# A transformer layer in one kernel: feed-forward products merged in fp32r on high and low parts, norms of q in fp32r, q and k0 of the next sequence moved into the step before

## The chip, the cores and the metric

The kernel runs on one core of one Trainium2 chip. It is written by hand for the core's engines: TensorE (PE in the profile; PEld is its weight load), VectorE (DVE), ScalarE (ACT), GpSimd (POOL) and SyncE (SP, which issues the stores). Each engine has its own list of instructions and works it off in order; engines wait for each other by semaphores that count up. The metric is the device time of one execution in microseconds. TensorE alone writes PSUM, a memory of eight banks in which products accumulate.

## What is computed

16 sequences of 512 tokens go through one layer of width 256. A table row is gathered for each token and a bias added (this is `h`). Then

```
xn = layernorm(h)
q, k, v = xn @ Wq, xn @ Wk, xn @ Wv          # 16 heads of 16
beta = sigmoid(xn @ Wb + bb)                 # one per token and head
q, k = q / |q|, k / |k|                      # per head
out = ((q @ k.T) * beta * tril) @ v          # linear attention, no softmax
h = h + out @ Wo
y = layernorm(h)
base = y @ base_W.T + base_b
shared = (y @ shared_A.T) @ shared_B.T       # rank 16
gate = top 2 of softmax(y @ router_W.T + router_b), made to sum to 1
routed = sum over 6 experts of gate_e * (y @ A_e.T) @ B_e.T   # rank 16 each
h = h + base + shared + routed
```

## The kernel before

**Pipeline.** `steps` runs every engine through 19 steps. In one step four sequences are in work, one per stage: `n` is gathered and normed, `a` gets q, k, v and their norms (the front stage), `b` its attention, `c` its feed-forward part. n = a + 1 = b + 2 = c + 3. Thirteen steps have all four stages; two of these stand in the loop's body. Within a step, each engine's order is written out in its own `run(n, a, b, c)`. A sequence is 4 tiles (t) of 128 tokens; a width of 256 is 2 halves (m or k) of 128.

**Front.** `n_x` turns xn on TensorE, `turned_out` copies it to `xT_high` (fp32r, a rounded fp32) and `x_low` keeps the remainder in `xT_low`. `a_qk` makes one half of q or k as three fp32r products, high x high, low x high and high x low, each over two k: six matmuls of 512 columns. `a_v` does the same for v and the beta logits of a tile, six matmuls of 272 columns. `a_k` turns k back to token order. `a_norm` sums q squared per head by an fp32 product with `headmask` (L872). All these products go through two PSUM banks in turn, in the order of the list FRONT; a bank is free when ScalarE (`take_q`, `take_kT`, `take_k`, `take_v`) or VectorE (`clamp_q`) has read it.

**Attention.** `b_kv` makes k times v per tile; `state_out` masks and adds them up to a running state (L596, L601). For each tile `b_scores` writes all four score banks (L893), VectorE's `mask` multiplies each by the causal mask (L578, four of 128x512), `b_heads` multiplies by v and, from tile 1 on, adds q times state. It waits for the tile's masks, for `kv_out` at tile 0 and for the previous tile's h2 from tile 1 on. `attn_out` scales by the norm of q, `b_project` multiplies by Wo (L947), `residual1` adds h (`h2_ready`) and takes the statistics of the second layernorm. The scores of the next tile wait for all masks of this one.

**Feed-forward.** `norm_2` makes yn, two tiles on POOL and two on ScalarE. `c_y` turns it, `take_y` copies it to yT (fp32), `c_lowrank` multiplies by all A and the router (118 columns, L967) into the bank `cps`. `gate_a`, `gate_rank`, `gate_b`, `gate_c` on VectorE rank the experts and scale the low-rank result to `aw` (ScalarE supplies the exponential in between). `c_turn` turns aw, ScalarE copies it, `c_low` (L992) multiplies by all B and adds to the base product `c_base` (L986), which stands in the score banks since the masks of tile 3 are done. `residual2` adds it to h2 and the next step's `b_scores(0)` waits for that (`out_ready`). An fp32 matmul appears as two records in the profile.

The only lines that matter for the order of TensorE around the change:

```
c_base(b, c, 0); n_x(n, a, 0); c_base(b, c, 1); n_x(n, a, 1); b_project(b, 3)
c_turn(c); c_base(b, c, 2); c_base(b, c, 3); c_low(c, t) for all t
# next step: a_qk q0, b_scores 0, a_qk q1, a_qk k0, b_kv, c_y 0, b_heads 0
```

Of the kernel before, what the change touches and what calls it, by code (L numbers as in the profile page):

```python
# [7 lines left out]
F32R = mybir.dt.float32r  # L8
# [18 lines left out]
E = 6  # L27
# [3 lines left out]
BR = AR + 1  # L31
VZ = 48
# [8 lines left out]
FRONT = ["q0", "q1", "k0", "k1", "t0", "t1", "t2", "t3", "v0", "v1", "v2", "v3", "n0", "n1"]  # L41
# [26 lines left out]


def adds_bias_early(seq):  # L70

    return isinstance(seq.number, int) and seq.number < 2
# [36 lines left out]
def build(nc, tokens, table, tok_bias, w_q, w_k, w_vb, bb, w_o, w_base, w_ar, w_b, router_b,  # L109
# [3 lines left out]
    with ExitStack() as ctx:  # L113
# [18 lines left out]
        wbase = sb("wbase", [P, KH, D])  # L132
        war = sb("war", [P, KH, NR])
# [4 lines left out]
        headmask = sb("headmask", [P, P])  # L138
        quadmask = sb("quadmask", [P, HALF])
# [5 lines left out]
        rows = sb("rows", [P, T, D])  # L145
# [15 lines left out]
        rq = [sb(f"rq{i}", [P, KH, L]) for i in range(2)]  # L161
        ksq = sb("ksq", [P, T, D])
# [26 lines left out]
        yT = sb("yT", [P, KH, L])  # L189
# [16 lines left out]
        score = [ps(f"score{i}", [P, KH, 2, P]) for i in range(GROUPS)]  # L206
# [17 lines left out]
        yn_ready = sem("yn_ready")  # L224
        pad_set = sem("pad_set")
        vz_ready = sem("vz_ready")
        q_halved = sem("q_halved")
        x_low_ready = sem("x_low_ready")
# [7 lines left out]
        cps_ready = sem("cps_ready")  # L236
        ffn_ready = sem("ffn_ready")
# [7 lines left out]
        rstd1_ready = sem("rstd1_ready")  # L245
        qln_done = sem("qln_done")
# [6 lines left out]
        yn_ready_act = sem("yn_ready_act")  # L253
# [5 lines left out]
        w_split = sem("w_split")  # L259
        wvb_high_ready = sem("wvb_high_ready")  # L260
# [15 lines left out]
        nmr2_ready = sem("nmr2_ready")  # L276
        gating = sem("gating")
# [6 lines left out]

        def ffn_bank(t):

            return score[t][:].rearrange("p k e l -> p (k e l)")[:, 0:D]
# [7 lines left out]
                 (wbase[:], w_base.rearrange("(k p) m -> p k m", p=P)),  # L295
                 (war[:], w_ar.rearrange("(k p) m -> p k m", p=P)), (wb[:], w_b),
# [4 lines left out]
        with nc.Block() as block:  # L301
# [25 lines left out]
            def _(pool):  # L327
                def gather(n):

                    nc.gpsimd.tensor_copy(idx[:], idx_all[:, bass.ds(n * T, T)]).then_inc(idx_copied, 1)  # L330
                    pool.wait_ge(idx_copied, n + 1)
# [16 lines left out]
                def halve_q(a, m):  # L348
# [764 lines left out]
```

## Time and profile before

| | |
|---|---|
| time, median of 3 runs | 642.25 us (640.26 to 642.42) |
| profiled execution | 640.2 us, its span 638.4 us |
| TensorE, VectorE, ScalarE, POOL busy | 92%, 72%, 44%, 35% |
| granted TensorE clock, mean | 0.995 of full |
| mean of VectorE instructions, ns | residual add 417, statistics 427, `knorm_v` 1209 + 195, beta logits 215, `x_low` 692, `beta_of` 184 + 553, v_factor 225, `attn_out` 420 |
| four transposes on TensorE, in the chain | 0.44 us |

The span is the time from the first instruction to the last. A mean of one instruction holds some 0.07 us in which the next one already runs. Matmul ends are modelled; where TensorE is loaded, the distance between starts is the better measure.

### The profile page before, as it was taken

To read this page: it belongs to the slowest core of one execution; us is meant where nothing else is said; L and a number is where in the kernel's file an instruction comes from. 1 tells how busy PE (TensorE), PEld (TensorE's weight loads), DVE (VectorE), ACT (ScalarE), POOL (GpSimd) and SP (SyncE) were. 2 spreads that over 40 slices of the span, in tenths; PEclk is the share of its full clock that TensorE was granted. 3 is DMA by queue.
4 is the path that set the end of the run, shared out by engine and by line. 5 is a ranking of instruction groups with operands and counts; after the bars stand their busy time and mean duration, and the time that the engine had idled before them with its cause. 6 is when DMAs were issued, how large, how long until landed. Compare 5 with 4: busy or idle time off the path is not lost.

```text
span 638.4 us, 16604 instructions
## 1 busy us (share of the span) xinstructions
PE 589.8 (92%) x6016; PEld 460.8 (72%) x6016; DVE 459.3 (72%) x1183; ACT 284.0 (44%) x689; POOL 225.0 (35%) x336
## 2 busy tenths in 40 slices
PE   0689899999999999999999999999999999999786
PEld 0467677777778777777777777787777778777564
DVE  2268778786868768686877869686786968667753
ACT  0563635445453534546353453645345454534011
POOL 4435352616143252604325260532526062201000
PEclk9989999999999999999999999999999999999989
DMA  5101010202010020201002020200102020000101
GB/s 157 34 1 35 2 35 2 68 2 67 2 50 16 0 66 0 66 0 58 8 4 62 0 66 0 66 0 31 34 0 66 0 66 0 34 1 1 35 2 66
DMA packets 14782, 19.16 MB, mean 30 GB/s; under 512 B 2610, under 2 KB 12707, under 8 KB 14755
## 3 DMA queue, kind: packets, MB, share of 16 engines
q1 hardware_dynamic: 11682, 10.40, 4.8%
q0 software_dynamic: 3072, 8.39, 4.7%
q8 instruction: 18, 0.29, 0.2%
q14 instruction: 10, 0.07, 0.0%
HBM read 10.39 MB, written 8.39 MB: 29 GB/s over the span
## 4 chain that ended last, share of the span: by engine, by line
PE 87%; DVE 6%; issue 3%; DMA 2%; ACT 2%; POOL 1%; POOLq 0%; DVEq 0%; ACTq 0%
PE front L850 14%; PE score L893 11%; PE attn L936 10%; PE score L986 8%; PE attn L947 8%; PE front L864 8%; PE cps L967 5%; PE attn L930 5%; PE front L872 5%; PE score L992 4%; PE front L835 2%; PE front L880 2%; PE attn L907 2%; DMA rows<-table_in,idx 1%; DVE state L596 1%
## 5 line engine op out<-in xcount | busy, mean ns | idle before, releaser
L578 DVE TENSOR_TENSOR probs<-score,causal 128x512 f32<-128x512 f32 x256 | 158.9, 683 | 47.6 <-PE score L893 47.5
L395 POOL TENSOR_TENSOR vz<-vraw,vscale 128x256 f32<-128x256 f32 x64 | 37.7, 622 | 123.1 <-DVE vscale L706 123.1
L936 PE MATMUL attn<-probs,vz 128*32 128x128 f32 x2048 | 70.0, 278 | 4.7 <-DVE state L596 4.7
L893 PE MATMUL score<-qeo,kT 32*128 32x256 f32 x1024 | 73.3, 400 | 0.6 <-issue 0.6
L334 POOL DMA_INDIRECT rows<-table_in,idx x64 | 62.4, 976 | 27.8 <-POOL idx L330 13.1
L365 POOL TENSOR_SCALAR xn<-rows,rstd,nmr 128x256 f32<-128x256 f32 x32 | 17.4, 552 | 149.3 <-DVE nmr L718 140.7
L947 PE MATMUL attn<-wo,attnT 128*128 128x256 f32 x256 | 65.9, 380 | 0.0
L936 PEld LDWEIGHTS attn<-probs,vz 128*32 128x32 f32 x2048 | 53.0, 110 | 16.5 <-issue 16.4
L986 PE MATMUL score<-wbase,yT 128*128 128x256 f32 x256 | 63.2, 382 | 0.0
L893 PEld LDWEIGHTS score<-qeo,kT 32*128 32x128 f32 x1024 | 46.3, 184 | 17.3 <-issue 15.9
L441 ACT ACTIVATE ksq<-front 128x256 f32<-128x256 f32 x64 | 24.6, 385 | 68.5 <-PE front L880 68.5
L986 PEld LDWEIGHTS score<-wbase,yT 128*128 128x128 f32 x256 | 46.6, 192 | 11.5 <-issue 7.1
L403 POOL TENSOR_SCALAR yn<-h,rstd,nmr 128x256 f32<-128x256 f32 x32 | 17.5, 558 | 85.1 <-DVE nmr L718 85.1
L947 PEld LDWEIGHTS attn<-wo,attnT 128*128 128x128 f32 x256 | 44.0, 190 | 3.8 <-DVE attnT L589 0.3
L353 POOL TENSOR_SCALAR qeo<-qT,halves 128x512 f32<-128x512 f32 x64 | 45.0, 716 | 4.3 <-ACT qT L415 3.7
L864 PE MATMUL front<-wvb_high,xT_high 128*128 128x272 f32 x128 | 45.0, 352 | 0.3 <-ACT ktok L415 0.2
L415 ACT ACTIVATE kT<-front 128x512 f32<-128x512 f32 x32 | 19.1, 598 | 57.3 <-PE front L850 57.3
L930 PE MATMUL attn<-qT,state 64*64 64x128 f32 x384 | 31.7, 282 | 11.4 <-issue 9.6
L930 PEld LDWEIGHTS attn<-qT,state 64*64 64x64 f32 x384 | 20.4, 132 | 29.0 <-issue 27.7
L712 DVE TENSOR_TENSOR xT_low<-front,xT_high 128x512 fp32r<-128x512 f32 x32 | 22.1, 692 | 25.3 <-ACT xT_high L463 25.1
L835 PE MATMUL front<-ident,xn 128*128 128x128 f32 x128 | 20.4, 284 | 20.8 <-POOL xn L365 19.3
L383 POOL TENSOR_TENSOR rows<-rows,bias_tok 128x256 f32<-128x256 f32 x56 | 39.1, 723 | 0.0
(100 smaller groups left out, 1225.3 us busy)
## 6 DMA issues: line engine op xcount, KB each, us to landing
result<-h SPq DMA_DIRECT2D x15, 512.0 KB, 2.8
rows<-table_in,idx POOLq DMA_INDIRECT x64, 2.8
result<-h SPq DMA_DIRECT2D x4, 128.0 KB, 1.8
vraw<-w_vb_in SPq DMA_DIRECT2D x1, 272.0 KB
ksq<-w_q_in SPq DMA_DIRECT2D x1, 256.0 KB, 3.4
ksq<-w_k_in SPq DMA_DIRECT2D x1, 256.0 KB, 4.2
wo<-w_o_in SPq DMA_DIRECT2D x1, 256.0 KB
wbase<-w_base_in SPq DMA_DIRECT2D x1, 256.0 KB
```

The source lines that it names most:

```text
L334: nc.gpsimd.indirect_dma_start(out=rows[:, t, :], out_offset=None, in_=table, in_offset=bass.IndirectOffsetOnAxis(ap=idx[:, t:t + 1], axis=0),
L353: last = nc.gpsimd.tensor_scalar(qeo[a.parity][:, m, :, e, :], qT[a.parity][:, m, :].rearrange("p (t l) -> p t l", t=T), halves[:, e:e + 1 ...
L383: nc.gpsimd.tensor_tensor(rows[:, t, :], rows[:, t, :], bias_tok[:], ALU.add).then_inc(rows_ready, 1)
L395: nc.gpsimd.tensor_tensor(v_heads(vz[a.parity], t, 0, PAIRS), v3, s3, ALU.mult) \
L578: nc.vector.tensor_tensor(probs[t % 2][:, g].rearrange("p m e l -> p (m e) l"), score[g][:].rearrange("p m e l -> p (m e) l"), causal[:].u ...
L850: mm = nc.tensor.matmul(dst[:], w[w_part][:, k, m * P:m * P + P], x[:, k, :], start=(k == 0 and i == 0), stop=(k == KH - 1 and i == len(pr ...
L864: mm = nc.tensor.matmul(dst[:, 0:D + H], x[:, k, t * P:t * P + P], wvb[w_part][:, k, :], start=(k == 0 and i == 0), stop=(k == KH - 1 and ...
L893: mm = nc.tensor.matmul(score[g][:, m].rearrange("p e l -> p (e l)"), kT[b.parity][rows_, m, t * P:t * P + P], qeo[b.parity][rows_, m, t]. ...
L930: nc.tensor.matmul(oT[rows_, m, :], state[rows_, t - 1, m, :], qT[b.parity][rows_, m, t * P:t * P + P], start=(m == 0), stop=False, skip_g ...
L936: mm = nc.tensor.matmul(oT[GP * g:GP * g + GP, m, :], vz[b.parity][:, t, 4 * m + g, DH * odd:DH * odd + 2 * DH], probs[t % 2][:, g, m, odd ...
L947: mm = nc.tensor.matmul(tok, attnT[t % 2][:, m, :], wo[:, m, :], start=(m == 0), stop=(m == KH - 1))
L986: nc.tensor.matmul(ffn_bank(t), yT[:, k, t * P:t * P + P], wbase[:, k, :], start=(k == 0), stop=False)
```

## The change

The weights of base, low-rank and router products become one matrix `wff` of 374 columns (FF = 256 + 118), split once by `split_ffn` into a high and a low fp32r part. y is split the same way: `take_y` writes `yT_high` and VectorE's new `y_low` the remainder. `c_ff` makes the merged product of a tile with three fp32r matmuls for each half, into the tile's score bank (now one tensor `score` of four banks). gate_a reads the logits and gate_c the low-rank part from there. `a_norm` becomes two fp32r products, on `qsq_high` (ScalarE, `square_high`) and `qsq_low` (POOL, `square_low`). All four yn tiles are made on ScalarE. `rows` has two buffers, so `gather(n)` waits for the h of an older sequence, and the copy `keep_h` is done one stage later. POOL adds the bias for every sequence but the first. The FRONT list has the norms before v.

The orders within a step become:

- TensorE: b_kv, b_scores 0, a_qk k1, c_y 0, a_k 0 and 1, b_heads 0, b_scores 1, a_k 2 and 3, b_project 0, a_norm 0 and 1, c_y 1, b_heads 1, b_scores 2, b_project 1, a_v 0 to 2, b_heads 2, b_scores 3, b_project 2, a_v 3, n_x 0, c_ff 0, n_x 1, c_ff 1 to 3, b_heads 3, q0 of n, b_project 3, q1 of n, c_turn, k0 of n, c_low 0 to 3.
- VectorE: mask 0, state_out, y_low 0, attn_out 0, mask 1, residual1 0, clamp_q 0 and 1, attn_out 1, y_low 1, mask 2, residual1 1, stats_1, attn_out 2, shift of n, mask 3, residual1 2, knorm_v, beta_logits, x_low 0 and 1, beta_of, v_factor, gate_a, gate_rank, attn_out 3, gate_b, gate_c, residual1 3, var_2, shift of b, residual2 0 to 3.
- ScalarE: square_high 0 and 1, take_kT 1, take_y 0, take_k 0 to 3, take_y 1, norm_q 0 and 1, take_v 0 to 2, rstd_1, norm_1, take_v 3, turned_out 0 and 1, norm_k, exp_beta, keep_h, exp_logits, take_q 0 and 1 of n, take_aw, rstd_2, take_kT 0 of n, norm_2.
- POOL: gather, square_low 0 and 1, add_bias, halve_q 0 and 1, norm_1, scale_v.

```diff
-FRONT = ["q0", "q1", "k0", "k1", "t0", "t1", "t2", "t3", "v0", "v1", "v2", "v3", "n0", "n1"]
+FRONT = ["q0", "q1", "k0", "k1", "t0", "t1", "t2", "t3", "n0", "n1", "v0", "v1", "v2", "v3"]
...
+                def square_low(a, m):
+                    pool.wait_ge(qsq_high_ready, a.at(KH, m + 1))
+                    nc.gpsimd.tensor_tensor(qsq_low[:, m, :], rq[a.parity][:, m, :], qsq_high[:, m, :],
+                                            ALU.subtract).then_inc(qsq_low_ready, 1)
...
+                def add_bias(n):
+                    pool.wait_ge(gathered, n.at(16 * T, 16 * T))
+                    for t in range(T):
+                        nc.gpsimd.tensor_tensor(rows[n.parity][:, t, :], rows[n.parity][:, t, :], bias_tok[:],
+                                                ALU.add).then_inc(rows_ready, 1)
...
+                def square_high(a, m):
+                    act.wait_ge(qsq_ready, a.at(KH, m + 1))
+                    nc.scalar.activation(qsq_high[:, m, :], rq[a.parity][:, m, :], ACT.Copy) \
+                        .then_inc(qsq_high_ready, 1)
...
+                    nc.scalar.activation(yT_high[:, k, :], cps[:, 0:L], ACT.Copy).then_inc(cps_out, 1)
...
-                    wait_for(act, cps_ready, b.at(4, -2))
-                    for t in range(T // 2, T):
+                    wait_for(act, cps_ready, b.at(3, -1))
+                    for t in range(T):
                         nc.scalar.activation(yn[:, t, :], h2[b.parity][:, t, :], ACT.Identity,
                                              bias=nmr2[:, t:t + 1], scale=rstd2[:, t:t + 1]) \
-                            .then_inc(yn_ready_act, 1)
+                            .then_inc(yn_ready, 1)
...
+                        nc.scalar.activation(h[a.parity][:, t, :], rows[a.parity][:, t, :], ACT.Copy) \
+                            .then_inc(h_ready, 1)
...
+                def y_low(c, k):
+                    dve.wait_ge(cps_out, c.at(3, k + 1))
+                    nc.vector.tensor_tensor(yT_low[:, k, :], cps[:], yT_high[:, k, :], ALU.subtract) \
+                        .then_inc(y_low_ready, 1)
+                def split_ffn():
+                    nc.vector.tensor_copy(wff[0][:], wff_raw[:]).then_inc(wff_high_ready, 1)
+                    dve.wait_ge(wff_high_ready, 1)
+                    nc.vector.tensor_tensor(wff[1][:], wff_raw[:], wff[0][:], ALU.subtract).then_inc(wff_split, 1)
...
+                    if n:
+                        x_low(n, 0)
+                        x_low(n, 1)
                     if a:
                         beta_of(a)
                         v_factor(a)
-                        clamp_q(a, 1)
-                    if n:
-                        x_low(n, 0)
-                        x_low(n, 1)
+                    if c:
+                        gate_a(c)
+                        gate_rank(c)
+                    if b:
+                        attn_out(b, 3)
+                    if c:
+                        gate_b(c)
+                        gate_c(c)
                     if b:
                         residual1(b, 3)
                         var_2(b)
                     if c:
                         for t in range(T):
                             residual2(c, t)
+                    if a and is_first(a):
+                        split_ffn()
...
-                    pe.wait_ge(front_out, a.at(NFA, FRONT_ACT.index(f"q{m}") + 1))
-                    nc.tensor.matmul(dst[:], headmask[:], rq[a.parity][:, m, :],
-                                     start=True, stop=True).then_inc(front_ready, 1)
+                    if is_first(a):
+                        pe.wait_ge(headmask_turned, 1)
+                    pe.wait_ge(qsq_high_ready, a.at(KH, m + 1))
+                    nc.tensor.matmul(dst[:], headmask_r[:], qsq_high[:, m, :], start=True, stop=False)
+                    pe.wait_ge(qsq_low_ready, a.at(KH, m + 1))
+                    nc.tensor.matmul(dst[:], headmask_r[:], qsq_low[:, m, :],
+                                     start=False, stop=True).then_inc(front_ready, 1)
...
-                def c_lowrank(c, tiles):
-                    pe.wait_ge(cps_out, c.at(3, 2))
-                    for t in tiles:
-                        for k in range(KH):
-                            mm = nc.tensor.matmul(cps[:, t * NR:t * NR + NR], yT[:, k, t * P:t * P + P], war[:, k, :],
-                                                  start=(k == 0), stop=(k == KH - 1))
-                    if t == T - 1:
-                        mm.then_inc(cps_ready, 1)
                 def c_turn(c):
+                    pe.wait_ge(y_low_ready, c.at(KH, KH))
                     pe.wait_ge(gating, c.at(GATE_STEPS, GATE_STEPS))
                     for t in range(T):
                         mm = nc.tensor.transpose(cps[0:BR, t * P:t * P + P], aw[:, t, :], ident[:])
                     mm.then_inc(cps_ready, 1)
-                def c_base(b, c, t):
+                def c_ff(b, c, t):
+                    if is_first(c):
+                        pe.wait_ge(wff_split, 1)
+                    pe.wait_ge(y_low_ready, c.at(KH, KH))
                     if b:
                         pe.wait_ge(masked, b.at(T * GROUPS, GROUPS * (T - 1) + t + 1))
                     else:
                         pe.wait_ge(out_ready, c.at(T, t + 1 - T))
                     for k in range(KH):
-                        nc.tensor.matmul(ffn_bank(t), yT[:, k, t * P:t * P + P], wbase[:, k, :],
-                                         start=(k == 0), stop=False)
+                        for i, (y, w_part) in enumerate(((yT_high, 0), (yT_high, 1), (yT_low, 0))):
+                            mm = nc.tensor.matmul(ffn[:, t, 0:FF], y[:, k, t * P:t * P + P], wff[w_part][:, k, :],
+                                                  start=(k == 0 and i == 0), stop=(k == KH - 1 and i == 2))
+                    mm.then_inc(ff_ready, 1)
                 def c_low(c, t):
                     pe.wait_ge(cps_out, c.at(3, 3))
-                    nc.tensor.matmul(ffn_bank(t), awT[:, t * P:t * P + P], wb[:], start=False, stop=True) \
-                        .then_inc(ffn_ready, 1)
+                    nc.tensor.matmul(ffn_bank(t), awT[:, t * P:t * P + P], wb[:], start=False, stop=True,
+                                     skip_group_check=True).then_inc(ffn_ready, 1)
```

## Rows read from the trace of the kernel before

**Rows 1.** The page, part 1: busy us, share of the span, instructions.
```profile
PE 589.8 (92%) x6016; PEld 460.8 (72%) x6016; DVE 459.3 (72%) x1183; ACT 284.0 (44%) x689; POOL 225.0 (35%) x336
```

**Rows 2.** Windows view, thirteen full steps: length, then busy us and instructions by engine.
```profile
73.40:554.00 480.60, 471.06 (x4888) 370.60 (x4888) 368.96 (x955) 231.79 (x566) 184.17 (x275) 1.00 0.09 28
```

**Rows 3.** Chain in order of time, one step: start us, us, what.
```profile
289.22 0.86 PE score L986 x4
...
322.03 0.86 PE front L872 x2
322.89 0.45 issue
...
325.01 1.06 PE front L872 x2
326.06 0.86 PE score L986 x4
...
335.89 2.99 PE front L850 x12
338.89 0.87 PE attn L907 x24
...
345.74 0.89 PE cps L967 x8
...
349.52 1.08 PE cps L967 x8
```

**Rows 4.** Timeline of TensorE: start us, us, line, operation, count, [idle before <-releaser].
```profile
282.80 0.29 PE L864 MATMUL front<-wvb_low,xT_high 128*128 128x272 f32 x1
...
283.29 0.29 PE L864 MATMUL front<-wvb_high,xT_low 128*128 128x272 f32 x1
...
299.52 0.63 PE L850 MATMUL front<-xT_high,wq_low 128*128 128x512 f32 x2
299.99 0.63 PE L850 MATMUL front<-xT_low,wq_high 128*128 128x512 f32 x2
...
340.49 1.08 PE L936 MATMUL attn<-probs,vz 128*32 128x128 f32 x32 [0.16 <-DVE state L596]
```

**Rows 5.** Timeline of VectorE in the last steps, same columns.
```profile
594.79 0.55 DVE L596 TENSOR_TENSOR state<-attn,quadmask 128x384 f32<-128x384 f32 x1
595.37 0.62 DVE L601 TENSOR_TENSOR state<-state 128x128 f32<-128x128 f32 x2
...
597.65 2.48 DVE L578 TENSOR_TENSOR probs<-score,causal 128x512 f32<-128x512 f32 x4 [0.61 <-PE score L893]
600.05 0.41 DVE L611 TENSOR_TENSOR h<-attn,h 128x256 f32<-128x256 f32 x1
...
627.69 0.18 DVE L633 TENSOR_TENSOR logit<-cps,brouter 128x24 f32<-128x24 f32 x1 [4.09 <-PE cps L967]
...
630.81 0.62 DVE L682 TENSOR_TENSOR aw<-cps,gate 128x448 f32<-128x448 f32 x1
```

**Rows 6.** Timeline of TensorE in the last steps, same columns.
```profile
595.48 1.08 PE L936 MATMUL attn<-probs,vz 128*32 128x128 f32 x32 [1.65 <-DVE state L596]
596.49 1.15 PE L893 MATMUL score<-qeo,kT 32*128 32x256 f32 x16
...
600.73 0.65 PE L930 MATMUL attn<-qT,state 64*64 64x128 f32 x8 [0.67 <-DVE h L611]
...
614.08 1.94 PE L936 MATMUL attn<-probs,vz 128*32 128x128 f32 x32
```

**Rows 7.** Timeline of ScalarE, the copy of k1.
```profile
344.26 0.60 ACT L415 ACTIVATE kT<-front 128x512 f32<-128x512 f32 x1 [3.30 <-PE front L850]
```

**Rows 8.** Timeline of VectorE in a full step, the state adds.
```profile
340.37 1.45 DVE L601 TENSOR_TENSOR state<-state 128x128 f32<-128x128 f32 x2
```

**Rows 9.** Groups view of POOL: busy us, mean ns, idle before and releaser.
```profile
L383 POOL TENSOR_TENSOR rows<-rows,bias_tok 128x256 f32<-128x256 f32 x56 | 39.1, 723 | 0.0
L395 POOL TENSOR_TENSOR vz<-vraw,vscale 128x256 f32<-128x256 f32 x64 | 37.7, 622 | 123.1 <-DVE vscale L706 123.1
```

More of the change, by code:

```diff
@@ L131, in build @@
         wo = sb("wo", [P, KH, D])
-        wbase = sb("wbase", [P, KH, D])
-        war = sb("war", [P, KH, NR])
+        wff_raw = sb("wff_raw", [P, KH, FF])
+        wff = [sb(f"wff_{part}", [P, KH, FF], F32R) for part in ("high", "low")]
         wb = sb("wb", [BR, D])
@@ L144, in build @@
         idx = sb("idx", [P, T], U32)
-        rows = sb("rows", [P, T, D])
+        rows = [sb(f"rows{i}", [P, T, D]) for i in range(2)]
         h = [sb(f"h{i}", [P, T, D]) for i in range(2)]
@@ L205, in build @@
         front = [ps(f"front{i}", [P, L]) for i in range(2)]
-        score = [ps(f"score{i}", [P, KH, 2, P]) for i in range(GROUPS)]
+        score = ps("score", [P, GROUPS, KH, 2, P])
         attn = ps("attn", [P, L])
@@ L334, in gather @@
                         nc.gpsimd.indirect_dma_start(
-                            out=rows[:, t, :], out_offset=None, in_=table,
+                            out=rows[n.parity][:, t, :], out_offset=None, in_=table,
                             in_offset=bass.IndirectOffsetOnAxis(ap=idx[:, t:t + 1], axis=0),
@@ L378, in run @@
                         halve_q(a, 1)
-                    if n and not adds_bias_early(n):
-                        pool.wait_ge(gathered, n.at(16 * T, 16 * T))
-                        for t in range(T):
-                            nc.gpsimd.tensor_tensor(rows[:, t, :], rows[:, t, :], bias_tok[:],
-                                                    ALU.add).then_inc(rows_ready, 1)
                     if n:
@@ L523, in run @@
                     if a:
-                        take_kT(a, 1)
+                        for t in range(T):
+                            take_k(a, t)
                     if c:
@@ L548, in run @@
                         turned_out(n, 1)
+                    if a:
+                        norm_k(a)
+                        exp_beta(a)
+                        keep_h(a)
                     if c:
-                        act.wait_ge(cps_ready, c.at(4, 4))
-                        nc.scalar.activation(awT[:], cps[0:BR, :], ACT.Copy).then_inc(cps_out, 1)
-                    if a:
-                        norm_q(a, 1)
+                        exp_logits(c)
+                    if n:
+                        take_q(n, 0)
+                        take_q(n, 1)
+                    if c:
+                        take_aw(c)
                     if b:
@@ L765, in run @@
                         residual1(b, 0)
+                    if a:
+                        clamp_q(a, 0)
+                        clamp_q(a, 1)
+                    if b:
+                        attn_out(b, 1)
+                    if c:
+                        y_low(c, 1)
+                    if b:
+                        mask(b, 2)
+                        residual1(b, 1)
                     if n:
```

252 lines of the change are left out of this document (120 added, 132 removed).

## Prediction

> **What bounds the kernel now.** I read the page first: TensorE is busy 92% of the span, VectorE 72% [rows 1]. A busy share alone settles nothing for pipelined matmuls, so next came the windows view over thirteen steps in which all four stages run: 480.60 us, of which VectorE works 368.96 [rows 2]. One piece that comes back in the chain (the first `c_base`, at 289.22 and at 326.06) puts a step at 36.84 [rows 3]; thirteen make 478.9, the other 1.6 is a start-up wait. Then that chain over one step [rows 3]. The reader should see TensorE's pieces touch each other, with two waits: 0.45 before head product 3 [rows 3] and 0.16 behind the state mask [rows 4]. A product's modelled end holds some 0.2 of drain that the next one hides, so from start to start these are 0.6 and 0.4, 1.0 a step. What leaves TensorE leaves the step, as long as nobody else becomes late. VectorE idles 480.60 - 368.96 = 111.6 us, 8.6 a step.
>
> **What goes.** A tile of `c_base` takes 0.86, four take 3.46. The low-rank product takes 0.89 + 1.08 = 1.97, the two fp32 norm products 0.86 + 1.06 = 1.92 [rows 3]. Together 7.35 us a step.
>
> **What comes.** The merged product is 24 fp32r matmuls of 374 columns, a width that no row has. At 512 columns two fp32r matmuls start 0.47 after the two before them, 0.235 each. At 272 columns four starts take 0.49, 0.1225 each [rows 4]. That is 0.00047 us a column between them, so 374 columns cost 0.170 and 24 cost 4.1. The norms become four fp32r matmuls of 512 columns, 0.94. A group that follows fp32 work pays about 0.1 more: twelve matmuls should take 2.82 and took 2.99 [rows 3]. Four tiles and two norms: 0.4. That is 5.4 a step, between 5.0 and 5.8. TensorE's work falls by 7.35 - 5.4 = 1.95 (1.55 to 2.35), from 36.84 - 1.0 = 35.8 to 33.9.
>
> The Trainium skill ("TensorE: Matmul & The Clock Gate", section "Back-to-back issue gap") gives columns / 2.4 + 2.5 ns for a warm matmul: 158 ns here, 3.8 us for 24, a step shorter by 0.3. The 272-column rows lie above it (122.5 ns against 116), so the sum goes by the rows.
>
> **New waits at the step's front.** Let TensorE begin a step at 0. The order is now kv, scores 0, k1, `c_y(0)`, two k tiles turned, heads 0. Ahead of the heads stand 0.87 + 1.08 + 1.50 + 0.44 + 0.44 = 4.33 us [rows 3] (scores are 1.15 long and 1.08 where another follows; for the turns see the table). Before, two q products and k0 lay in there as well. VectorE needs longer than 4.33. In the last steps, where nothing else covers this loop, the masks start 1.16 after the scores, residual 0 comes 2.40 after the masks' start, the state mask runs 0.55 and heads 0 start 0.14 behind it [rows 5, 6]. So masks 2.03 to 4.43, state to 4.99, heads 0 at 5.14: a wait of 0.8. Another candidate ends sooner: k1 ends at 3.45, ScalarE's copy of it takes 0.60 [rows 7], and the turns can go at 4.4 and end at 4.9.
>
> Heads 0 end at 6.15 (1.01 [rows 6]). VectorE does the two state adds, 1.43 [rows 8], the new `y_low(0)` (512 columns out of PSUM like a mask, four of which take 2.48 [rows 5], so 0.62) and attn_out(0) 0.4. At 7.45 it starts the masks, whose scores are there since 7.31; they end at 9.85, the residual add takes 0.41 and heads 1 follow 0.23 later [rows 5, 6], at 10.5. TensorE has scores 1.08, two turns 0.44, projection 0.86, norms 1.0 and `c_y(1)` 0.44, and stands at 10.0: a wait of 0.5. By the same round heads 2 could go at 16.1; TensorE with heads 1, scores, projection and three v products arrives at 16.6. Before heads 3 it has 4 us of `c_ff`, so the old wait of 0.6 goes. New waits 1.3, old ones 1.0.
>
> **The gate chain in the tail.** It lay in the middle of the step. Now it starts when `c_ff(3)` ends, and the turn of aw waits for its last operation. From logit to aw it takes 630.81 + 0.62 - 627.69 = 3.74 [rows 5], with attn_out(3) in it 4.14. TensorE covers it with heads 3 at 1.59, q0 1.49, projection 0.86 and q1 1.45 of the next sequence, 5.4. Slack 5.4 - 4.14 - 0.15 = 1.1, so I price it at nothing; without the cover it is 4.3 a step. VectorE must be free when `c_ff(3)` ends, about 26.2. Mask 3 ends at 21.8; then come a residual pair, `knorm_v`, the beta logits, two `x_low` and `beta_of` with v_factor, 0.8 + 1.4 + 0.15 + 1.25 + 0.95 by the table, to 26.4. That is a tie, and 0.2 of the slack may go. q0 has its `x_low` by 25.4 and wants it at 27.8.
>
> **Other queues.** ScalarE now does take_q(n), take_aw, rstd_2, take_kT(n, 0) and then all four yn tiles, until about 1.5 into the next step; behind them wait only `square_high` and k1's copy, and `c_y(0)` wants yn at 3.5. It gains 2.4 us a step on 231.79 / 13 = 17.8 [rows 2]. POOL loses two yn tiles and gains two `square_low`. No row has a 512-wide tensor_tensor there; the 256-wide ones took 0.62 and 0.72 [rows 9], so 0.62 to 1.45 each, and I take 1.45. They run from 2.1 to 5.0, with the gather's issue done before; the norms want them at 8.5. The cover is 3.5 us and the cost nothing; past it each us passes on to heads 1. The gather has a `rows` buffer of its own and waits for an older h. SP's stores stay. VectorE works 28.4 + 1.3 = 29.7 of a step.
>
> **Sum.** A step: 33.9 + 1.3 = 35.2. Thirteen: 457.6 against 480.6, -23.0. Head of the program: the same products in the same order, one norm pair of 1 us less and an earlier second gather, against 1.6 of splitting w_ff on VectorE: -1 (-3 to 0.5). Tail: step 14 has no next sequence, so no q covers the gates: +0.5. The last step runs turns, low parts, merged product, gates and aw's turn one after the other; 3.9 us of base and low-rank products no longer lie beside or ahead of the 3.74, while two more copy-and-subtract hops and 4.1 us of product come in: about +3. The clock fell between pieces there before, a 1.08 us head product taking 1.94 [rows 6]; a longer stretch of that is +1. Together +4 to +5, I take 4.5 (2 to 8). Span 638.4 - 23.0 - 1 + 4.5 = 618.9. The profiled execution took 640.2, 1.8 over its span and 2.05 under the median of the runs: 622.8, said as 623.
>
> **Rivals.**
> (a) TensorE hardly waits. Step 33.9, span 638.4 - 39.9 + 3.5 = 602, time 606; with half of the waits, 614. Against it: the score, mask, head round shows 5.2 from heads 0 to heads 1 with TensorE unloaded [rows 6], so it is the data's own length.
> (b) The gate chain eats its slack. It now runs while POOL scales v, four tensor_tensor of 0.62 [rows 9] that v_factor releases directly ahead of gate_a. Two state adds took 0.62 with POOL idle [rows 5] and 1.43 beside POOL's halving [rows 8], 0.4 more for each operation on two SBUF tiles. Gate_a and gate_rank have four of these: +1.6, less 0.9 of slack, is 0.7 a step, so 623 + 9 = 632. For it: the chain was never beside POOL before. Against: the scaling is over when the chain is half through.
> The Trainium skill ("SBUF — State Buffer", section "Who interferes with whom") calls the port pair that VectorE and GpSimd share an exclusive lock. Its reading of the diagram extends that to a VectorE operation with two SBUF inputs against a GpSimd one that reads SBUF; the state adds agree.
> (c) Slower. VectorE reaches gate_a long after `c_ff(3)`, as `beta_of` waits for ScalarE's exp behind turned_out and norm_k, and x_low for n_x. The place is the turn of aw. It decides from 1.1 + 1.6 = 2.7 us a step on; 4 us late makes the step 38.1 and the time 661. Against: by the walk the exp is there at 24.7.
> (d) No change: the front waits are twice mine and the tail at its upper bound, step 36.5, 643.
> That fp32r gives nothing at 374 columns is excluded by 272 and 512.
>
> **Chances.** My forecast 0.55, with its own range 617 to 628; (a) 0.15, (b) 0.17, (c) 0.07, (d) 0.06. The wide range reaches half into (a) and past (b), 611 to 636, and leaves out 0.18. Faster by over 0.5%, about what a measurement of this kernel can tell from no change, means under 639: 0.88. Same 0.05, slower 0.07.
>
> **What would show it.** Right: a step of about 35.2; merged matmuls 0.17 apart; waits of some 0.8 before heads 0 (released by the state mask) and 0.5 before heads 1 (by h2); the turn of aw without idle time in full steps and with 2 us or more of it in the last; `square_low` ready before the norms ask. Wrong: TensorE idle before aw's turn or the norms in every step, VectorE busy for 95% of a step, a merged product over 5 us a step, or a granted clock under 1.00 in full steps.

## The result, and the profile after

The changed kernel takes 635.29 us (median of 6 runs, 629.3 to 636.92) against 642.34 (640.26 to 644.49): ratio 0.9889, 95% interval 0.9845 to 0.9933. It is faster, and the time lies within the wide range, but the gain is 7 us where 19 were forecast. The forecast was wrong in size by more than a factor of two. The profiled execution took 629.3 us, span 627.3, granted clock 0.986; the other runs had 0.970 to 0.978 (0.970 is a seventh run of 637.56 us that the median leaves out).

The page's part 1 and the first line of its chain, of the changed kernel. Against [rows 1], VectorE rose from 72% to 78% of the span and TensorE fell by 2 points; a quarter of the chain is VectorE's now, where it was 6%.

```profile
PE 567.0 (90%) x5888; PEld 452.1 (72%) x5888; DVE 491.8 (78%) x1214; ACT 314.4 (50%) x753; POOL 256.2 (41%) x340
...
PE 65%; DVE 24%; issue 6%; ACT 2%; DMA 1%; POOL 1%; DVEq 0%; POOLq 0%; ACTq 0%
```

Windows view of the changed kernel: the thirteen full steps (from one kv product to the one thirteen steps later), then the last three steps one by one. The columns are those of [rows 2].

```profile
77.86:538.48 460.62, 449.58 (x4785) 361.19 (x4785) 395.63 (x975) 255.86 (x616) 206.64 (x272) 1.00 0.09 29
538.48:572.25 33.77, 29.62 (x343) 23.68 (x342) 27.36 (x65) 14.46 (x37) 8.06 (x10) 1.00 0.05 16
572.25:603.67 31.42, 23.22 (x301) 18.03 (x301) 22.32 (x57) 4.42 (x11) 0.00 (x0) 1.00 0.06 19
603.67:627.30 23.63, 13.37 (x45) 10.87 (x43) 7.14 (x22) 2.89 (x6) 0.00 (x0) 0.71 0.13 44
```

And the last three steps of the kernel before, cut at its q0, at its scores and at its first turn of y:

```profile
554.24:591.25 37.01, 35.72 (x370) 27.76 (x369) 25.31 (x64) 15.29 (x37) 6.88 (x12) 1.00 0.05 15
591.25:622.98 31.73, 25.41 (x308) 19.84 (x309) 20.47 (x53) 3.61 (x8) 1.09 (x2) 0.95 0.05 18
622.98:638.40 15.42, 9.19 (x53) 7.38 (x51) 5.75 (x20) 2.02 (x4) 0.00 (x0) 1.00 0.19 68
```

The reader should see three things. The full steps took 480.60 [rows 2] and take 460.62. Step 14 was 37.01, of which some 4.4 are q0, q1 and k0, which the change moved ahead; so 32.6 has become 33.77, and step 15 went from 31.73 to 31.42. (The window of [rows 2] ends at 554.00 and q0 starts at 554.24; these 0.24 us belong to the tail below.) The last step went from 15.42 to 23.63, and its granted clock (third number from the right) from 1.00 to 0.71.

Timeline of TensorE of the changed kernel in a full step (start us, us, line, operation, count, idle before and who ended it):

```profile
330.65 0.66 PE L934 MATMUL front<-ident,kT 128*128 128x128 f32 x4 [0.25 <-ACT kT L431]
331.49 1.08 PE L990 MATMUL attn<-probs,vz 128*32 128x128 f32 x32 [0.18 <-DVE state L627]
...
335.88 0.60 PE L1013 MATMUL cps<-ident,yn 128*128 128x128 f32 x4
336.58 0.65 PE L984 MATMUL attn<-qT,state 64*64 64x128 f32 x8
...
350.15 0.34 PE L1035 MATMUL score<-wff_low,yT_high 128*128 128x374 f32 x1
350.33 0.34 PE L1035 MATMUL score<-wff_high,yT_low 128*128 128x374 f32 x1
...
354.76 0.62 PE L900 MATMUL front<-xT_low,wq_high 128*128 128x512 f32 x2
355.68 1.13 PE L1001 MATMUL attn<-wo,attnT 128*128 128x256 f32 x4 [0.29 <-DVE attnT L620]
...
358.04 0.60 PE L1021 MATMUL cps<-ident,aw 128*113 128x128 f32 x4
```

The walk is there in its order: the turns of k wait for ScalarE's copy, heads 0 for the state mask, heads 1 (336.58) come 5.1 after heads 0. They start 0.70 after the turn of y ahead of them, which is 0.44 long in a chain: a wait of 0.3 where 0.5 was reckoned. Merged matmuls start 0.17 to 0.18 apart. The turn of aw (358.04) has no idle time, but projection 3 (355.68) waits 0.29 for attn_out, which stands inside the gate chain. That chain on VectorE, same columns:

```profile
352.24 0.18 DVE L664 TENSOR_TENSOR logit<-score,brouter 128x24 f32<-128x24 f32 x1
...
352.67 0.47 DVE L669 TENSOR_TENSOR lsub<-logit,lmax 128x24 f32<-128x24 f32 x1
353.07 0.94 DVE L672 TENSOR_TENSOR above<-logit 128x144 f32<-128x144 f32 x2
354.04 0.76 DVE L682 TENSOR_TENSOR above<-above,order 128x288 f32<-128x288 f32 x1
...
355.21 0.42 DVE L620 SCALAR_TENSOR_TENSOR attnT<-attn,rq 128x256 f32<-128x256 f32 x1
...
356.58 0.62 DVE L712 TENSOR_TENSOR aw<-score,gate 128x448 f32<-128x448 f32 x1
```

From logit to aw it takes 356.58 + 0.62 - 352.24 = 4.96 with attn_out (355.21) in it, where 4.14 was reckoned from [rows 5]. POOL scales v at that moment:

```profile
352.48 2.80 POOL L400 TENSOR_TENSOR vz<-vraw,vscale 128x256 f32<-128x256 f32 x4 [5.80 <-DVE vscale L736]
```

And the last step, TensorE:

```profile
608.89 0.52 PE L1035 MATMUL score<-wff_low,yT_high 128*128 128x374 f32 x1
609.20 0.51 PE L1035 MATMUL score<-wff_high,yT_low 128*128 128x374 f32 x1
...
614.34 0.33 PE L1035 MATMUL score<-wff_low,yT_high 128*128 128x374 f32 x1
614.51 0.33 PE L1035 MATMUL score<-wff_high,yT_low 128*128 128x374 f32 x1
...
619.28 1.17 PE L1021 MATMUL cps<-ident,aw 128*113 128x128 f32 x4 [3.93 <-DVE aw L712]
621.13 3.57 PE L1042 MATMUL score<-wb,awT 113*128 113x256 f32 x8 [0.69 <-ACT awT L484]
```

The merged matmuls run 0.31 apart, and 0.17 apart only for the last quarter, from 614.16 on. aw's turn waits 3.93 for the gates and runs at half the clock again, and the eight records of c_low take 3.57 where they take 1.99 in a full step. A piece of TensorE's work that ran at half the clock is called cold from here on.

### The profile page after: what moved, and what is told of

It reads as the page before. It is cut to its first block, busy times and chain, and to the rows that moved or that the text cites. A ratio compares the mean times of both kernels' runs of the same rounds, so it can differ in the third digit from the quotient of the medians.

```text
span 627.3 us, 16492 instructions
## 1 busy us (share of the span) xinstructions
PE 567.0 (90%) x5888; PEld 452.1 (72%) x5888; DVE 491.8 (78%) x1214; ACT 314.4 (50%) x753; POOL 256.2 (41%) x340
## 4 chain that ended last, share of the span: by engine, by line
PE 65%; DVE 24%; issue 6%; ACT 2%; DMA 1%; POOL 1%; DVEq 0%; POOLq 0%; ACTq 0%
PE score L947 11%; DVE probs L609 9%; PE front L900 8%; PE attn L1001 8%; PE attn L990 8%; PE front L914 7%; PE score L1035 6%; PE score L1042 5%; PE attn L984 3%; DVE above L672 2%; PE attn L961 2%; DVE above L682 2%; DVE kn L720 2%; PE front L934 1%; PE cps L1021 1%
## 5 line engine op out<-in xcount | busy, mean ns | idle before, releaser
L400 POOL TENSOR_TENSOR vz<-vraw,vscale 128x256 f32<-128x256 f32 x64 | 44.8, 730 | 102.7 <-DVE vscale L736 99.1
L1001 PE MATMUL attn<-wo,attnT 128*128 128x256 f32 x256 | 70.9, 399 | 7.1 <-DVE attnT L620 7.1
L372 POOL TENSOR_TENSOR qsq_low<-rq,qsq_high 128x512 fp32r<-128x512 f32 x32 | 40.4, 1284 | 39.7 <-ACT qsq_high L469 39.6
L431 ACT ACTIVATE vraw<-front 128x272 f32<-128x272 f32 x64 | 25.4, 397 | 46.0 <-PE front L914 45.9
L1035 PE MATMUL score<-wff_high,yT_high 128*128 128x374 f32 x128 | 46.4, 363 | 1.4 <-DVE yT_low L748 1.4
L463 ACT ACTIVATE rq<-front 128x512 f32<-128x512 f32 x32 | 19.1, 597 | 55.7 <-DVE attnT L620 30.1
L1035 PE MATMUL score<-wff_high,yT_low 128*128 128x374 f32 x128 | 43.8, 342 | 0.0
L1035 PE MATMUL score<-wff_low,yT_high 128*128 128x374 f32 x128 | 43.7, 341 | 0.0
L389 POOL TENSOR_TENSOR rows<-rows,bias_tok 128x256 f32<-128x256 f32 x60 | 43.1, 747 | 0.0
L914 PE MATMUL front<-wvb_high,xT_low 128*128 128x272 f32 x128 | 37.3, 291 | 0.0
```

Of the source, the lines that this page charges most:

```text
L372: nc.gpsimd.tensor_tensor(qsq_low[:, m, :], rq[a.parity][:, m, :], qsq_high[:, m, :], ALU.subtract).then_inc(qsq_low_ready, 1)
L389: nc.gpsimd.tensor_tensor(rows[n.parity][:, t, :], rows[n.parity][:, t, :], bias_tok[:], ALU.add).then_inc(rows_ready, 1)
L400: nc.gpsimd.tensor_tensor(v_heads(vz[a.parity], t, 0, PAIRS), v3, s3, ALU.mult) \
L914: mm = nc.tensor.matmul(dst[:, 0:D + H], x[:, k, t * P:t * P + P], wvb[w_part][:, k, :], start=(k == 0 and i == 0), stop=(k == KH - 1 and ...
L1001: mm = nc.tensor.matmul(tok, attnT[t % 2][:, m, :], wo[:, m, :], start=(m == 0), stop=(m == KH - 1))
L1035: mm = nc.tensor.matmul(ffn[:, t, 0:FF], y[:, k, t * P:t * P + P], wff[w_part][:, k, :], start=(k == 0 and i == 0), stop=(k == KH - 1 and ...
```

## The experiments

Eleven runs followed. Each was compared with runs of the kernel before on its own chip, and three chips were used, so differences between runs are taken from these ratios where both have one. The changed kernel without an edit (r5) is the reference.

| run | edit | time, us | ratio to before (95%) | full step, us |
|---|---|---|---|---|
| r1 | changed kernel again, one run | 631.17 | | 35.35 |
| r5 | changed kernel again | 634.07 | 0.9915 (0.9889 to 0.9940) | 35.36 |
| r2 | idle time of the last steps filled | 626.43 | 0.9778 (0.9741 to 0.9814) | 35.35 |
| r3 | v scaled after gate_rank | 626.97 | 0.9794 (0.9759 to 0.9829) | 34.92 |
| r4 | q0 and q1 behind the turn of aw | 664.69 | 1.0361 (1.0316 to 1.0406) | 37.51 |
| r6 | r2 and r3 together | 621.96 | 0.9709 (0.9688 to 0.9731) | 34.94 |
| r7 | norms in fp32 | 642.79 | 1.0030 (1.0002 to 1.0058) | 36.03 |
| r8 | merged product in fp32 | 644.65 | 1.0061 (1.0029 to 1.0092) | 36.19 |
| r9 | kernel before, last two steps filled | 638.97 | 0.9972 (0.9948 to 0.9995) | 36.87 |
| r10 | r7 and r8 together | 652.51 | 1.0183 (1.0149 to 1.0216) | 36.87 |
| r11 | r6, and TensorE busy while it waits for the first rows | 617.93 | 0.9632 (0.9596 to 0.9669) | 34.94 |

A full step is the distance of the kv products of steps 2 and 14, divided by 12; in r4 it is that of two neighbours. After the result, theory 1 was that the missing gain lies in a tail that runs at half the clock. Theory 2 was that the new front waits let the clock fall in full steps too. Rival (b) of the prediction, POOL beside the gate chain, was the third.

**Unchanged, r1 and r5.**

> The changed kernel once more, unchanged, to see where the granted clock falls in an ordinary execution (the profiled one had 0.986 and 629.3 us, the other runs 0.970 to 0.978 and about 635). Theory 1 (the tail is cold): full steps stay at 35.35 us and clock 1.00; the loss of clock beyond the profiled one lies in the last two steps after 572 us. Theory 2 (the clock falls within full steps too, at the new waits at a step's front): one or more of the thirteen full steps is longer than 35.4 us at a clock under 1.00.

> The changed kernel unchanged, beside the three below on one chip, as their reference and for its granted clock in six executions. If the clock is what separates its ordinary executions (635 us) from the profiled one (629.3), span and clock go together over the runs: about 0.5 us for each 0.001 of clock, and the profile shows the low clock after the last full step, not in the full ones.

The full steps are the same in both, at clock 1.00. Both profiles show one more cold piece than the profiled execution had: head product 0 of step 15. Here it is in the first profile of the changed kernel, then in r1:

```profile
577.36 1.08 PE L990 MATMUL attn<-probs,vz 128*32 128x128 f32 x32 [2.52 <-DVE state L627]
```

```profile
577.33 1.94 PE L990 MATMUL attn<-probs,vz 128*32 128x128 f32 x32 [2.52 <-DVE state L627]
```

The same kernel waits the same 2.52 us, and the product is cold in one execution and not in the other. Windows view of r1, step 15 and the last step:

```profile
572.23:606.64 34.41, 26.21 (x302) 20.09 (x301) 22.29 (x57) 4.42 (x11) 0.00 (x0) 0.90 0.05 16
606.64:629.10 22.46, 12.19 (x45) 9.48 (x43) 7.13 (x22) 2.89 (x6) 0.00 (x0) 0.75 0.14 47
```

The span follows the clock over r5's six runs, and over the 23 runs of the kernel before:

```
r5:      clock 0.970  0.978  0.978  0.981  0.981  0.986     span 635.5  631.7  632.3  630.6  632.8  628.8
before:  clock 0.987 (2 runs) 643.0 and 643.2;  0.992 to 0.995 (15 runs) 637.8 to 641.1;  1.000 (6 runs) 636.1 to 637.2
```

That is 0.4 to 0.5 us for each 0.001. Theory 1 holds and theory 2 falls for the executions that were profiled (clock 0.986); for those at 0.970 to 0.981 see "Still open".

**The last steps filled, r2, and the control, r9.**

```diff
+                def fill(k):
+                    for i in range(k):
+                        nc.tensor.matmul(front[0][:], ident[:], wo[:].rearrange("p k m -> p (k m)"),
+                                         start=True, stop=True)
...
+                        if not a:
+                            fill(3)
                         b_heads(b, 0)
...
+                        if not b:
+                            fill(4)
                         c_turn(c)
```

> The changed kernel with idle TensorE time in the last three steps filled: fp32 products of 0.86 us into a front bank that nobody reads (1 before projection 3 and 1 after the turn of aw when there is no n; 3, 2, 2 before heads 0, 1, 2 when there is no a; in the last step 2 before and 2 after the second turn of y and 4 before the turn of aw). Nothing else is changed. If the last step is long because its products run at half the clock (24 merged products took 6.8 us there against 4.2 in a full step, c_low 3.57 against 1.99), the last step falls from 23.6 us by 4 to 5, at clock 1.00, and the time by 4 to 8 us against the changed kernel (ratio to the kernel before 0.98 or less). If its length is the chain of waits alone, nothing comes back and the fillers cost up to 2 us.

> Control: the kernel before, with the same kind of fillers in its last two steps (2, 1, 1, 3 before heads 0 to 3, 1 and 1 around the second turn of y, 2 before the turn of aw). Its mean clock is 0.995, so if the fillers only restore the clock it gains little, 0 to 2 us. If they gain it the same 8 us as the changed kernel, the clock says nothing about the change.

r2 is 0.0137 of the kernel before under r5, 8.8 us, with intervals of 0.0025 and 0.0036 on the two ratios: somewhat more than the 4 to 8 expected. The last step of its profile:

```profile
607.35:626.70 19.35, 15.82 (x63) 9.94 (x61) 7.13 (x22) 2.88 (x6) 0.00 (x0) 0.98 0.16 54
```

19.35 at 0.98, against 22.46 at 0.75 and 23.63 at 0.71. So 3.1 to 4.3 of the last step's growth was clock (4 to 5 were expected), and 3.9 (19.35 less 15.42) is the chain's own length. The runs of r2 had 0.991 to 1.000, at 1.000 a span of 623.3. Its profiled execution, at 0.991, still had cold pieces ahead of the last step: step 14 took 35.35 at 0.95, and the first full step began 2.1 later than in the changed kernel (79.93 against 77.86), with the clock at 0.81 between 30 and 48 us. So the 8.8 us are read from the runs; this one profile, of r2's slowest run, shows only the part in the last step. The control gained 0.0028 (ratio 0.9972), 1.8 us, at a median clock of 1.000: the kernel before had little to get back. The fillers returned much time only to the kernel in which the change had opened waits; the two kernels differ in that by some 7 us.

**v scaled later, r3.**

```diff
                     pool.wait_ge(knorm, a.at(KNORM_STEPS, KNORM_STEPS))
+                    if c:
+                        pool.wait_ge(gating, c.at(GATE_STEPS, 6))
```

> The changed kernel, but POOL scales v only after gate_rank (one more wait). In the changed kernel the chain from logit to aw takes 4.96 us in a full step and 4.15 in a step without POOL. If POOL beside it stretches the operations on two SBUF tiles, the chain returns to about 4.15, projection 3 no longer waits 0.2 to 0.3, a step is 35.15 instead of 35.35 and the time 2 to 3 us less. If it is the semaphores' own length, nothing changes in the chain.

VectorE and POOL of r3:

```profile
349.31 0.18 DVE L671 TENSOR_TENSOR lsub<-logit,lmax 128x24 f32<-128x24 f32 x1
349.41 0.52 DVE L674 TENSOR_TENSOR above<-logit 128x144 f32<-128x144 f32 x2
349.96 0.46 DVE L684 TENSOR_TENSOR above<-above,order 128x288 f32<-128x288 f32 x1
...
350.82 0.41 DVE L622 SCALAR_TENSOR_TENSOR attnT<-attn,rq 128x256 f32<-128x256 f32 x1
351.15 0.58 DVE L697 SCALAR_TENSOR_TENSOR esel<-rank,elog 128x24 f32<-128x24 f32 x1
```

```profile
351.07 2.36 POOL L402 TENSOR_TENSOR vz<-vraw,vscale 128x256 f32<-128x256 f32 x4 [7.78 <-DVE rank L689]
```

lsub took 0.47 beside POOL and takes 0.18; the two comparisons 0.94 and 0.52; the multiplication by `order` 0.76 and 0.46. From logit (348.88 here) to the end of attn_out it takes 2.35, where it took 3.39. Part of the stretch has moved to the operations behind attn_out (esel 0.58, 0.17 in the changed kernel), and the turn of aw does not wait for them. Waits of TensorE in eleven full steps (in total, times, longest), first of the changed kernel, then of r3:

```profile
PE attn L1001 <- DVE attnT L620: 2.8, 11, 0.3
```

```profile
PE attn L992 <- DVE state L629: 2.0, 11, 0.2
PE attn L986 <- DVE h L645: 1.2, 6, 0.2
```

The wait of projection 3 is gone. TensorE of r3 there:

```profile
351.40 0.62 PE L902 MATMUL front<-xT_low,wq_high 128*128 128x512 f32 x2
351.86 1.02 PE L1003 MATMUL attn<-wo,attnT 128*128 128x256 f32 x4
```

From q0's last pair to projection 3 it is 0.46, and was 0.92 (354.76 to 355.68). The step fell by 0.43, twice what was expected, as the expectation took the visible wait of 0.2 to 0.3 and left out the drain of 0.2 that the prediction itself adds from start to start. 13 times 0.43 is 5.6 of the 7.7 us by which r3's ratio lies under r5's. Rival (b)'s mechanism is shown; its size was 0.4 a step and not 0.7. This is what the Trainium skill states ("SBUF — State Buffer", section "Who interferes with whom") of a VectorE instruction with two SBUF inputs against a GpSimd instruction that reads SBUF. The trace agrees, at 0.2 to 0.4 us an operation.

**The cover taken away, r4.**

```diff
-                        a_qk(n, "q", wq, 0)
                     if b:
                         b_project(b, 3)
-                    if n:
-                        a_qk(n, "q", wq, 1)
                     if c:
                         c_turn(c)
                     if n:
+                        a_qk(n, "q", wq, 0)
+                        a_qk(n, "q", wq, 1)
                         a_qk(n, "k", wk, 0)
```

> The changed kernel with q0 and q1 of the next sequence behind the turn of aw instead of in front of it (ScalarE's take_aw ahead of take_q to match). This takes the cover of the gate chain away. By the walk heads 3 end at 354.6 in the step where aw is ready at 357.2, with projection 3 in between: a wait of about 2.6 us a step before the turn, less what the copy of aw no longer costs: step 37.5 to 38, time about 30 us above the changed kernel, 3% above the kernel before. If the gates are not what the moved q products cover, the step stays near 35.4.

```profile
344.55 1.13 PE L1001 MATMUL attn<-wo,attnT 128*128 128x256 f32 x4 [1.78 <-DVE attnT L620]
346.13 0.69 PE L1021 MATMUL cps<-ident,aw 128*113 128x128 f32 x4 [0.46 <-DVE aw L712]
...
352.79 0.92 PE L961 MATMUL attn<-vz,ktok 128*64 128x64 f32 x24
...
390.30 0.92 PE L961 MATMUL attn<-vz,ktok 128*64 128x64 f32 x24
```

The step is 37.51, 2.2 above the changed kernel. The wait stands where the gates are: 1.78 before projection 3 and 0.46 before the turn. The q products moved here do cover the chain, and without them the change is a loss of 3.6%. The clock fell in the first few of these full steps as well (0.89 between 120 and 130 us), and over steps 2 to 14 the mean is 37.60.

**The parts alone, r7, r8 and r10.**

The norms, r7:

```diff
-                    nc.tensor.matmul(dst[:], headmask_r[:], qsq_high[:, m, :], start=True, stop=False)
-                    nc.tensor.matmul(dst[:], headmask_r[:], qsq_low[:, m, :],
-                                     start=False, stop=True).then_inc(front_ready, 1)
+                    nc.tensor.matmul(dst[:], headmask[:], rq[a.parity][:, m, :],
+                                     start=True, stop=True).then_inc(front_ready, 1)
```

The merged product, r8:

```diff
-                        for i, (y, w_part) in enumerate(((yT_high, 0), (yT_high, 1), (yT_low, 0))):
-                            mm = nc.tensor.matmul(ffn[:, t, 0:FF], y[:, k, t * P:t * P + P], wff[w_part][:, k, :],
-                                                  start=(k == 0 and i == 0), stop=(k == KH - 1 and i == 2))
+                        mm = nc.tensor.matmul(ffn[:, t, 0:FF], yT_high[:, k, t * P:t * P + P], wff_raw[:, k, :],
+                                              start=(k == 0), stop=(k == KH - 1))
```

> The changed kernel with the norms as one fp32 product each, as before (no square_high on ScalarE, no square_low on POOL). By the prediction's sum the fp32 pair costs 1.9 us where the fp32r set costs 1.0: TensorE works 0.9 more a step. At this place TensorE waits 0.5 before heads 1 anyway, so 0.4 to 0.5 of it is hidden: step about 35.8, time 5 to 7 us above the changed kernel. If the norms had their full price the time would be 12 above; if TensorE's work at this place did not count at all, 0.

> The changed kernel with the merged product in plain fp32: eight matmuls of 374 columns a step instead of 24 in fp32r, and no y_low on VectorE. By columns (256 columns took 0.43 for two records) a matmul of 374 takes 0.63, eight take 5.05 against 4.15: TensorE works 0.9 more, VectorE 1.25 less, which moves heads 0 and 1 by nothing (masks start when scores are there) to 0.3. Step 35.9 to 36.2, time 8 to 11 us above the changed kernel; that is what fp32r alone is worth, and the rest of the 7.35 - 5.4 us comes from the merging. If VectorE were the bound, the kernel would get faster.

> The changed kernel with norms and merged product both in fp32 (no high and low parts of y or q squared): what is left of the change is the merging into 374 columns, the new order and the q products moved into the step before. The single edits made a step 0.68 and 0.84 longer; if they add, the step is 36.85, the same as before the change (36.84): the order and the merging then gain nothing in full steps, as the merged fp32 product saves 0.4 of TensorE and the new front waits take 0.3. The time would still be above the kernel before by the bare tail: about 650. If part of each is hidden by the other's wait, the step is over 36.9; if the order itself brought a gain, it is under 36.5.

The kv products of steps 2 and 14 in TensorE's timeline of r10; in r7 they start at 115.78 and 548.10, in r8 at 114.39 and 548.72:

```profile
115.13 0.92 PE L950 MATMUL attn<-vz,ktok 128*64 128x64 f32 x24
```

```profile
557.57 0.92 PE L950 MATMUL attn<-vz,ktok 128*64 128x64 f32 x24
```

The steps are 0.68, 0.84 and 1.52 longer than the changed kernel's, 36.87 with both: 0.68 and 0.84 add up to the third figure. So the two fp32r parts are worth 1.5 us a step, and all that a full step gained (36.86 to 35.35 between the same two kv products). The merging into 374 columns and the new order together gain nothing there. The merged fp32 product takes 5.14 in r10, 0.3 under the base and low-rank products before; that the new waits eat these 0.3 fits, but no run separates the two. In time r10 is 12 us slower than the kernel before at an equal step. Its profile puts this in the tail: from the kv product of step 14 to the end it takes 90.4, before 78.4 and the 1.1 of scores that lay ahead of that product, 10.9 more. The head and the first full step are not longer than before. r7 came out 8.7 us above r5, where 5 to 7 were expected. Its clock was that of r5 (0.971 to 0.987, r5 0.970 to 0.986); 13 times 0.68 is 8.8, so none of the norms' work was hidden behind the wait before heads 1. r8's 10.6 us lie in the expected 8 to 11.

**Both edits, r6.** The diffs of r2 and r3 in one kernel.

> Both edits that gave time back: idle TensorE time of the last steps filled, and v scaled after gate_rank. If they are independent the gains add: full steps of 34.92 us, the last step about 19.5, time about 620 (7 us for the fillers and 6 for the scaling under the changed kernel of this call). If the scaling's gain was clock and not the step, the sum is smaller, 624.

621.96, ratio 0.9709. Under r5's 0.9915 that is 0.0206, where the two edits alone gave 0.0137 and 0.0121, 0.0258 together, with intervals of about 0.004 each. They add up within that error, though the time lies between the 620 expected for independent gains and the 624 for the rival. The profile decides for the first: the full step is 34.94, r3's 34.92, and the last step takes 19.27 at clock 1.00.

**Start filled, r11.**

```diff
                 pe.wait_ge(ident_loaded, 16)
+                for i in range(46):
+                    nc.tensor.matmul(front[0][:, 0:P], ident[:], ident[:], start=True, stop=True)
```

> The version with fillers and later scaling of v, and 46 fp32 products of the identity with itself on TensorE while it waits for the first normed rows (from about 5 to 17 us). The first q products took 0.43 each there against 0.23 in full steps. If the head's clock is what they lack, the products from 21 to 28 us come 2 to 4 us sooner, of which waits on ScalarE hide a part: time 618 to 621 against 622. If the head is set by the copies on ScalarE and VectorE, it stays at 622.

```profile
5.01 12.01 PE L867 MATMUL front<-ident 128*128 128x128 f32 x92 [5.01 <-DMA ident<-ident_in]
...
19.23 0.98 PE L889 MATMUL front<-ident,xn 128*128 128x128 f32 x7 [0.21 <-POOL xn L382]
21.23 0.71 PE L904 MATMUL front<-xT_high,wq_high 128*128 128x512 f32 x2 [1.02 <-DVE xT_low L744]
21.77 1.02 PE L904 MATMUL front<-xT_high,wq_low 128*128 128x512 f32 x2
```

It is the fastest version, 617.93, 3.7% under the kernel before. But only seven turns (0.98 for seven, 2.20 for eight in r6) and two q matmuls ran at the full clock; the next ones were at half again, after waits of 1.66, 0.21 and 1.02. The k products of the head start only 0.3 earlier than in r6 (27.02 against 27.35). The expected 2 to 4 us came with the median (4.0, and 4.9 by the ratios), but where is not shown: the two profiles part between the first and the second kv product, 31.38 against 34.70, and r6 had the clock at 0.95 there, while r1, r3 and r5, without this edit, took 30.2 at 1.00. The mean clock does not help here: between 20 and 30 us r6's record reads 1.00, although its q matmuls started 0.43 apart.

## Why the prediction was wrong

| term | predicted | profiled execution |
|---|---|---|
| TensorE work that comes, a step | +5.4 | +5.4 (merged 4.38, norms 1.04, start to start) |
| full step | 35.2 | 35.35 |
| thirteen steps | -23.0 | -20.0 |
| head | -1 | +0.1 |
| tail | +4.5 (2 to 8) | +8.8 |
| span | -19.5 | -11.1 |
| profiled under median | 2.05 | 6.0 |

The head is 77.86 (first full step after) less 73.40 (before), less the 4.4 us of products that moved over that line. The tail is 88.8 less (84.4 - 4.4). The last step is 8.2 of it, step 14 with the 0.24 us ahead of it 0.9, step 15 -0.3.

**Right.** What bounds the kernel; the cost of 374 columns, 0.172 (0.170 reckoned); the front waits in place, order and releaser, with the second 0.3 long and not 0.5; that q0 and q1 cover most of the gates; `square_low` in time (2.54 us for both); q copies, yn and gather hidden. Heads 0 start 5.11 after kv, 5.14 by the walk. The estimate by the formula of the Trainium skill ("TensorE: Matmul & The Clock Gate", section "Back-to-back issue gap"), 158 ns for 374 columns, is below the 0.172 us of the trace.

**Failed first: the tail.** "Together +4 to +5, I take 4.5". The chain's length in the last step was 0.9 too short (+3 said, 3.9 shown by r2). The clock was the larger miss: "a longer stretch of that is +1" was 3 to 4 in the last step, for three quarters of the merged product and all of c_low ran at half. The row that should have warned was there: head product 3 at 1.94 [rows 6] came after a wait of 2.91, in the kernel before:

```profile
613.23 0.93 PE L930 MATMUL attn<-qT,state 64*64 64x128 f32 x8 [2.91 <-issue]
```

The new last step has waits of 1.4, 1.4 and 3.9 in a row.

**Failed second: the median.** The sum took over the 2.05 us by which the profiled execution lay under the median. That distance is no constant. It goes with the spread of the clock, and the change made the clock lower and its spread wider: the kernel before runs at 0.987 to 1.000, the changed one at 0.970 to 0.986. Span and clock of r5, the gain of r2 and the small gain of r9 show this. It cost 4 us of the forecast. The 2.05 itself came from three runs: over 11, 17 and 23 later runs the kernel before has medians of 640.2 to 640.5, the profiled execution's own time.

**Failed third: the gates priced at nothing.** "Slack 5.4 - 4.14 - 0.15 = 1.1, so I price it at nothing" looks at the turn of aw alone. Projection 3 stands before it and waits for attn_out(3), which the change puts behind gate_rank. Its cover is heads 3 and q0 alone, and by r3's rows the slack there is 0.6 (351.86 less 351.23, the end of attn_out). POOL's scaling made this part of the chain 1.0 longer, so rival (b) cost 0.43 a step. That the full step came out only 0.15 above the sum is luck in part: without POOL beside it the step is 34.92 (r3), so the rest of the sum was 0.28 too high, 0.2 of it the wait before heads 1. Over thirteen steps 0.15 makes 2 us.

**Small.** Step 1 took 1.1 more than a full step: projection 0 waits there and no norm is ready. The head gained nothing.

These add to the miss: 3.0 in full steps with step 1, 1.1 in the head, 4.3 in the tail, 4 in the median, 12.4 of the 12.5 us (635.29 less 622.8).

**Still open.** Which pieces are cold in runs at 0.970 to 0.978 of the changed kernel: its profiles fell on executions at 0.986. The nearest is r3, at 0.980. Its full steps are at 1.00; step 14 is cold in part, 1.5 longer than the 33.77 of the changed kernel, and step 15 begins cold as well:

```profile
532.60:567.90 35.30, 31.41 (x344) 24.74 (x343) 27.20 (x65) 15.21 (x38) 7.63 (x10) 0.94 0.05 16
```

The profile of r7, at 0.975, has its falls between 30 and 50, from 580 to 610 and from 620 on and none in full steps. Both speak for head and tail, but they are other kernels. Why the clock falls after the same wait in one execution and not in the other is open too.

## What to carry to other kernels

Moving a serial chain to the end of a pipelined step costs nothing while the next sequence's work covers it, and its full length where there is no next one: price the last steps by themselves, with the gaps and with the clock that the gaps cost. Where several operations are covered by the same work, reckon the slack of each one that TensorE waits for, and not of the last alone. Read span against granted clock over all runs before taking one execution's distance to the median as given. When a chain of small VectorE operations is moved, look at what GpSimd does in its new place.

## What the runs showed of the hardware

- The span was 0.4 to 0.5 us shorter for each 0.001 more of mean granted clock, over 29 runs. After waits of 1.4 us in the last step the granted clock was 0.50, 1.2 GHz, from 608 to 614 us, and matmuls of 374 columns started 0.31 apart instead of 0.17.
- After the same wait of 2.52 us the same 32 matmuls took 1.08 us in one execution and 1.94 in two others.
- Useless matmuls in such waits gave back 8.8 us in one kernel and 1.8 us in the other, by their ratios (0.9915 to 0.9778, and 1 to 0.9972).
- A VectorE operation with two SBUF inputs took 0.2 to 0.4 us more while GpSimd ran tensor_tensor on SBUF: 128x24 from 0.18 to 0.47, 128x288 from 0.46 to 0.76.
- Between start and start a warm fp32r matmul of 374 columns took 0.172 us. Norms and merged product in high and low fp32r parts took 0.68 and 0.84 us a step less than in fp32.
- Only TensorE writes PSUM in these kernels. That is how they are written; no run shows that another engine could not.
